# Second block of layer 1: shifted rows by DMA, unshifted rows in PSUM, and the rests of x later

**Trace summary.** How to read it: one execution, slowest core, us unless ns; L and a number is a source line. 1 busy time by engine, 2 the same in 40 slices (tenths; PEclk the granted TensorE clock), 3 DMA queues, 4 the chain that set the end, 5 groups by cost and what they waited for, 6 DMA issues and landing times.

```text
span 88.8 us, 1640 instructions; the slowest of 8 cores (87.7 to 88.8 us)
## 1 busy us (share of the span) xinstructions
PE 85.0 (96%) x498; PEld 64.6 (73%) x498; DVE 67.2 (76%) x216; ACT 51.6 (58%) x161; POOL 63.5 (72%) x72
## 2 busy tenths in 40 slices
PE   5999999999999999999999999999999999999980
PEld 5965355544788887887888888788788888878660
DVE  4429956775097997999798698699699868899521
ACT  3662569700688478288378658837828847921310
POOL 1288699999228988958867878886985896897000
PEclk9999999999999999999999999999999999999999
DMA  1989999999993000000000000000000000000010
GB/s 29 175 215 253 324 319 317 329 344 312 353 361 136 0 4 0 0 0 15 0 0 0 11 0 0 0 0 0 4 0 0 0 0 0 0 4 7 0 29 8
DMA packets 3521, 7.88 MB, mean 89 GB/s; under 512 B 682, under 2 KB 1130, under 8 KB 3384
## 3 DMA queue, kind: packets, MB, share of 16 engines
q1 hardware_dynamic: 3460, 7.69, 28.4%
q10 hardware_dynamic: 52, 0.08, 0.2%
HBM read 7.67 MB, written 0.10 MB: 88 GB/s over the span
## 4 chain that ended last, share of the span: by engine, by line
PE 91%; DVE 4%; ACT 2%; issue 1%; POOL 0%; DVEq 0%; POOLq 0%
PE vbank L298 9%; PE vbank L299 9%; PE vbank L300 9%; PE sbank L296 8%; PE sbank L295 8%; PE sbank L294 7%; PE Sbank L268 7%; PE l1bank L268 5%; PE vbank L322 5%; PE Sbank L316 3%; PE vbank L296 3%; PE vbank L295 3%; PE vbank L294 3%; PE l1bank L335 3%; PE vbank L335 2%; PE vbank L259 2%
## 5 line engine op out<-in xcount | busy, mean ns | idle before, releaser
L511 DVE SCALAR_TENSOR_TENSOR acc<-vbank,xcol,acc 128x128 f32<-128x128 f32 x168 | 46.0, 343 | 6.4 <-PE vbank L300 6.0
L410 ACT ACTIVATE prod<-sbank,xcol 128x128 f32<-128x128 f32 x128 | 36.4, 370 | 16.6 <-PE sbank L296 16.4
L575 POOL TENSOR_TENSOR prod<-prod,prod 128x512 f32<-128x512 f32 x24 | 31.1, 1294 | 6.9 <-ACT prod L410 3.9
L298 PE MATMUL vbank<-w1h,x1l 128*128 128x512 f32 (+1 forms) x37 | 15.6, 420 | 0.0
L299 PE MATMUL vbank<-w1h,x1h 128*128 128x512 f32 (+1 forms) x37 | 14.1, 380 | 0.0
L300 PE MATMUL vbank<-w1l,x1h 128*128 128x512 f32 (+1 forms) x37 | 14.1, 380 | 0.0
L565 POOL TENSOR_TENSOR w1l<-w1raw,w1h 128x512 fp32r<-128x512 f32 (+1 forms) x10 | 12.1, 1259 | 0.7 <-ACT w1h L366 0.7
L294 PE MATMUL sbank<-w1h,x1h 128*128 128x512 f32 x29 | 11.7, 404 | 0.0
L296 PE MATMUL sbank<-w1h,x1l 128*128 128x512 f32 x29 | 11.4, 393 | 0.0
L295 PE MATMUL sbank<-w1l,x1h 128*128 128x512 f32 x29 | 11.4, 392 | 0.0
L588 POOL TENSOR_TENSOR prod<-prod,acc 128x256 f32<-128x256 f32 x7 | 5.2, 738 | 4.7 <-DVE acc L511 4.7
(11 more groups left out here) (66 smaller groups left out, 110.3 us busy)
## 6 DMA issues: line engine op xcount, KB each, us to landing
w1raw<-w SPq DMA_DIRECT2D x9, 256.0 KB, 7.7
w2raw<-w SPq DMA_DIRECT2D x4, 512.0 KB, 13.7
xd<-xdiag SPq DMA_DIRECT2D x1, 1280.0 KB, 11.8
w0pair<-w SPq DMA_DIRECT2D x3, 256.0 KB, 5.8
w2raw<-w SPq DMA_DIRECT2D x1, 448.0 KB, 15.9
w1raw<-w SPq DMA_DIRECT2D x1, 192.0 KB, 8.5
xcol<-xcols SPq DMA_DIRECT2D x1, 156.0 KB, 8.9
w0pair<-w SPq DMA_DIRECT2D x1, 128.0 KB, 2.7
```

The source lines that it names most:

```text
L298: pe.matmul(out, l, wh, start=True, stop=False)
L410: op = act.activation(out[:, e * M:(e + 1) * M], sbank[k % RING][:, e * M:(e + 1) * M], ACT.Copy, scale=xcol[:, j * F + f + e:j * F + f + ...
L511: op = dve.scalar_tensor_tensor(a, src, x, a, ALU.mult, ALU.add)
L575: pool.tensor_tensor(p[:, :], o[:, :], p[:, :], ALU.add).then_inc(adds_done[j], 1)
```

**Starting point.**

| | before |
|---|---|
| time, median of 3 runs (lowest to highest) | 90.99 us (90.81 to 102.18) |
| profiled execution: its own time | 90.54 us |
| profiled execution: span of the slowest core | 88.8 us |
| spans of the eight cores | 87.7 to 88.8 us |
| TensorE matmul busy | 85.0 us, 96% |
| VectorE, ScalarE, GpSimd busy | 67.2, 51.6, 63.5 us |
| chain that ended last, on TensorE | 91% |
| DMA | 7.88 MB, of which 7.69 MB on the queue of SyncE |

**Task.**

```python
r_inputs: (512, 39, 16); f0: (39*39, 128); f1, f2: (128*39, 128)
x0 = xk = inputs
for W in (f0, f1, f2):
    z = jnp.einsum('bfd,bgd->bfgd', x0, xk).reshape(b, f * g, d)
    cur = jnp.einsum('bpd,pm->bmd', z, W)
    outs.append(cur)
    xk = cur
return jnp.sum(jnp.concatenate(outs, axis=1), axis=-1)
```

**Change tried.** For the second block of columns the host passes the shifted rows as an input, `xshift`, and a DMA in four parts puts them where the products go, in `z`. VectorE multiplies them in place by the unshifted rows, which stay in their PSUM bank. The parts are queued between the pieces of `w1`, and `xcol` comes ahead of the last three pieces. The first block takes its shifts from four banks; its unshifted rows and those of the second block have a bank each. The rests of the second half of x are made behind the fifth product, not the second. The order of ScalarE's work on `w1` and `x1` changes a little.

```diff
--- before.py
+++ after.py
@@ -62,9 +62,12 @@
 WARM, WARM_COLS = 40, 128
 
 
-SHIFTED = [(0, t) for t in range(-1, PT)] + [(1, t) for t in range(-1, PT)]
+SHIFTED = [(0, t) for t in range(-1, PT)] + [(1, -1)]
+Z1_PARTS = [(0, 2), (2, 4), (4, 6), (6, 7)]
+LOADS = ["w0", "w1", "w2", "z0", "w3", "z1", "w4", "z2", "w5", "z3", "w6", "xcol", "w7", "w8", "w9"]
 SHIFT_AT = {item: u for u, item in enumerate(SHIFTED)}
 AHEAD = 5
+NO_SHIFT = [(0, 3), (0, 4)]
 SEL_PARTS = [(-1, 0), (0, 1), (1, 4)]
 SEL_BY_ACT = (4, PT)
 SYM_AFTER = [[], [], [0, 1, 2, 3]]
@@ -92,7 +95,7 @@
     return F * min(SPT, SHIFTS - SPT * t)
 
 
-def cin(nc, xrows, xcols, xdiag, w0, w1, w2, y12t, y3):
+def cin(nc, xrows, xshift, xcols, xdiag, w0, w1, w2, y12t, y3):
     with ExitStack() as ctx:
         def sb(name, shape, dt=F32):
             return ctx.enter_context(nc.sbuf_tensor(name, shape, dt))
@@ -107,7 +110,7 @@
         xrow = sb("xrow", [F, SEL + N])
         xhl = sb("xhl", [ROWS_HL, N], F32R)
         sel = sb("sel", [ROWS_HL, PT + 1, ROWS], F32R)
-        base = sb("base", [ROWS, N])
+        base = sb("base", [ROWS, BW])
         z = sb("z", [ROWS, PT, N])
         w0pair = sb("w0pair", [P, PT, 2, M])
         w0sym = sb("w0sym", [ROWS, PT, M])
@@ -141,7 +144,8 @@
         Sbanks = [[l1bank if j in (0, 2) else Sbank, sbank[1]] for j in range(TILES)]
         y3bank = [l1bank, vbank[0]]
         l1out = [l1bank[:, :], Sbank[:, :]]
-        shift_banks = [vbank[0], sbank[0], vbank[1], sbank[1], vbank[2], sbank[2]]
+        shift_banks = [sbank[0], vbank[1], sbank[1], vbank[2]]
+        base_bank = [vbank[0], sbank[2]]
 
         zeros_ready = sem("zeros_ready")
         table_ready = sem("table_ready")
@@ -156,6 +160,7 @@
         w0_loaded = [sem(f"w0_loaded{i}") for i in range(len(W0_PARTS))]
         w1_loaded = [sem(f"w1_loaded{i}") for i in range(NG)]
         w2_loaded = [sem(f"w2_loaded{i}") for i in range(len(W2_LOADS))]
+        z1_loaded = [sem(f"z1_loaded{i}") for i in range(len(Z1_PARTS))]
         xcol_loaded = sem("xcol_loaded")
         xd_loaded = sem("xd_loaded")
         w0sym_ready = sem("w0sym_ready")
@@ -194,8 +199,13 @@
             f, n = PIECES[i]
             engine.dma_start(w1raw[:, cols(f, n)], w1[:, cols(f, n)]).then_inc(w1_loaded[i], 16)
 
+        def load_z1(engine, part):
+            t0, t1 = Z1_PARTS[part]
+            r = rows_of(t1 - 1)
+            engine.dma_start(z[0:r, t0:t1, BW:N], xshift[0:r, t0:t1, :]).then_inc(z1_loaded[part], 16)
+
         def shift_bank(k, t):
-            return shift_banks[SHIFT_AT[k, t] % len(shift_banks)]
+            return base_bank[k] if t < 0 else shift_banks[t % len(shift_banks)]
 
         def cols_of(k):
             return slice(k * BW, (k + 1) * BW)
@@ -220,9 +230,13 @@
             sp.dma_start(xrow[:, c0:c1], xrows[:, c0:c1]).then_inc(x_loaded[0], 16)
             for part, (t0, t1) in enumerate(W0_PARTS):
                 sp.dma_start(w0pair[:, t0:t1, :, :], w0[:, t0:t1, :, :]).then_inc(w0_loaded[part], 16)
-            for i in range(NG):
-                load_w1(sp, i)
-            sp.dma_start(xcol[:, :], xcols[:, :]).then_inc(xcol_loaded, 16)
+            for what in LOADS:
+                if what == "xcol":
+                    sp.dma_start(xcol[:, :], xcols[:, :]).then_inc(xcol_loaded, 16)
+                elif what[0] == "z":
+                    load_z1(sp, int(what[1]))
+                else:
+                    load_w1(sp, int(what[1]))
             sp.dma_start(xd[:, :], xdiag[:, :]).then_inc(xd_loaded, 16)
             for part, (i0, i1) in enumerate(W2_LOADS):
                 at = slice(PIECES[i0][0] * M, sum(PIECES[i1 - 1]) * M)
@@ -242,19 +256,14 @@
         def _(pe):
             def shift(k, t):
 
-                u = SHIFT_AT[k, t]
                 if t < 0:
                     pe.wait_ge(rest_ready, (k + 1) * HEADS // NB)
                 if k == 0 and t in [a for a, _ in SEL_PARTS]:
                     pe.wait_ge(sel_ready, 2 * ([a for a, _ in SEL_PARTS].index(t) + 1))
                 if (k, t) == (0, SEL_BY_ACT[0]):
                     pe.wait_ge(sel_act_ready, 2)
-                if u >= len(shift_banks):
-                    was = SHIFTED[u - len(shift_banks)]
-                    if was[1] < 0:
-                        pe.wait_ge(base_ready, was[0] + 1)
-                    else:
-                        pe.wait_ge(z_ready, was[0] * PT + was[1] + 1)
+                if t >= len(shift_banks):
+                    pe.wait_ge(z_ready, t - len(shift_banks) + 1)
                 r = rows_of(max(t, 0))
                 pe.matmul(shift_bank(k, t)[0:r, :], sel[:, t + 1, 0:r], xhl[:, cols_of(k)],
                           start=True, stop=True).then_inc(shift_full, 1)
@@ -345,7 +354,7 @@
             for k in range(NB):
                 for t in range(PT):
                     layer1(k, t)
-                    if todo:
+                    if todo and (k, t) not in NO_SHIFT:
                         shift(*todo.pop(0))
             for j, i in STEPS:
                 scores(j, i)
@@ -369,9 +378,9 @@
                 at = slice(part * HW, (part + 1) * HW)
                 act.activation(xhl[0:F, at], xrow[:, SEL + part * HW:SEL + (part + 1) * HW], ACT.Copy).then_inc(head_ready, 1)
 
-            def copy_base(k):
-                act.wait_ge(shift_full, SHIFT_AT[k, -1] + 1)
-                act.activation(base[:, cols_of(k)], shift_bank(k, -1)[0:ROWS, :], ACT.Copy).then_inc(base_ready, 1)
+            def copy_base():
+                act.wait_ge(shift_full, SHIFT_AT[0, -1] + 1)
+                act.activation(base[:, :], shift_bank(0, -1)[0:ROWS, :], ACT.Copy).then_inc(base_ready, 1)
 
             def head_x1(k):
                 act.wait_ge(l1_done, k + 1)
@@ -423,18 +432,15 @@
             act.wait_ge(gap_ready, 2)
             act.activation(sel_out(0, *SEL_BY_ACT), sel_in(*SEL_BY_ACT), ACT.Copy).then_inc(sel_act_ready, 1)
             act.activation(sel_out(REST_ROW, *SEL_BY_ACT), sel_in(*SEL_BY_ACT), ACT.Copy).then_inc(sel_act_ready, 1)
-            copy_base(0)
+            copy_base()
             act.wait_ge(x_loaded[1], 16)
             head_x(2)
             head_x(3)
-            for i in range(3):
-                head_w1(i)
-            copy_base(1)
-            for i in range(3, 8):
+            for i in range(4):
                 head_w1(i)
             head_x1(0)
-            head_w1(8)
-            head_w1(9)
+            for i in range(4, NG):
+                head_w1(i)
             head_x1(1)
             act.wait_ge(xcol_loaded, 16)
             for j, i in STEPS:
@@ -457,11 +463,19 @@
 
             def products(k, t):
                 r = rows_of(t)
-                if t == 0:
-                    dve.wait_ge(base_ready, k + 1)
-                dve.wait_ge(shift_full, SHIFT_AT[k, t] + 1)
-                dve.tensor_tensor(z[0:r, t, cols_of(k)], shift_bank(k, t)[0:r, :], base[0:r, cols_of(k)],
-                                  ALU.mult).then_inc(z_ready, 1)
+                if k:
+                    dve.wait_ge(z1_loaded[[t < t1 for _, t1 in Z1_PARTS].index(True)], 16)
+                    if t == 0:
+                        dve.wait_ge(shift_full, SHIFT_AT[k, -1] + 1)
+                    shifted = z[0:r, t, cols_of(k)]
+                    unshifted = shift_bank(k, -1)[0:r, :]
+                else:
+                    if t == 0:
+                        dve.wait_ge(base_ready, 1)
+                    dve.wait_ge(shift_full, SHIFT_AT[k, t] + 1)
+                    shifted = shift_bank(k, t)[0:r, :]
+                    unshifted = base[0:r, :]
+                dve.tensor_tensor(z[0:r, t, cols_of(k)], shifted, unshifted, ALU.mult).then_inc(z_ready, 1)
 
             def rest_x1(k):
                 dve.wait_ge(x1h_ready, k + 1)
@@ -527,16 +541,17 @@
             rest_x(0)
             rest_x(1)
             products(0, 0)
-            products(0, 1)
+            for t in range(1, 5):
+                products(0, t)
             dve.wait_ge(x_loaded[1], 16)
             rest_x(2)
             rest_x(3)
-            for t in range(2, PT):
+            for t in range(5, PT):
                 products(0, t)
-            for t in range(4):
+            for t in range(3):
                 products(1, t)
             rest_x1(0)
-            for t in range(4, PT):
+            for t in range(3, PT):
                 products(1, t)
             sum_y1(0)
             dve.wait_ge(xcol_loaded, 16)
@@ -616,7 +631,7 @@
                 fold(j)
 
 
-_INS = ["xrows", "xcols", "xdiag", "w0", "w1", "w2"]
+_INS = ["xrows", "xshift", "xcols", "xdiag", "w0", "w1", "w2"]
 
 
 def kernel(r_inputs, L0_rec_f0, L0_rec_f1, L0_rec_f2):
@@ -646,6 +661,10 @@
 
 
         rows = x.transpose(1, 0, 2).reshape(F, N)
+        moved = np.zeros((ROWS, PT, BW), x.dtype)
+        for s in range(SHIFTS):
+            at = F * (s % SPT)
+            moved[at:at + F, s // SPT, :] = np.roll(rows, -s, axis=0)[:, N - BW:]
```

(2 more changed lines are left out.)

**After the run.** New time over old: 1.0589, so slower.

| | before | after |
|---|---|---|
| time, median (lowest to highest) | 90.9 us (90.73 to 102.18), 4 runs | 96.53 us (95.54 to 97.45), 4 runs |
| ratio after to before, 95% interval | | 1.0589 [1.0474, 1.0704] |
| profiled execution: its own time, span | 90.54, 88.8 us | 95.54, 93.7 us |
| spans of the eight cores | 87.7 to 88.8 us | 91.0 to 93.7 us |
| TensorE matmul busy | 85.0 us, 96% | 87.1 us, 93% |

The kernel is slower by 5.6 us. The ratios compare fast executions alone: those in which a pair of cores is granted a TensorE clock of 0.81 for nearly the whole span (102.18 us is one of before) are left out, and so are those over 1.5% above the kernel's fastest (97.45 us is one of after). On a second chip the same kernel took 97.66 us against 90.97, 1.0713 [1.0664, 1.0761].

What follows compares the result with a forecast made beforehand. TensorE was taken to bound the kernel, before and after. Gains of 1.6 and 0.7 us, less about 0.3 and some 0.7, start the scores about 1.3 us earlier; 90.99 - 1.4 = 89.6 us, range 88.8 to 90.9.

Steps and rivals of the forecast that it cites:

- Step 1: Second block: removing seven shift matmuls of 0.23 us each from TensorE's chain gains 1.6 us.
- Step 2: First block: product 2 ahead of two rests of 1.29 us removes 0.7 us of wait; about 0.3 us comes back.
- Step 3: DMA queue: 1.6 MB of shifted rows at 0.87 us per 256 KB; late fifth product loses some 0.7 us.
- The slower side: DMA queue at two thirds of the forecast rate: last w1 piece lands at 30.1, kernel 94.0 us; chance slower 0.05.

**Why the prediction was wrong.**

The kernel went from 90.9 to 96.53 us where 89.6 was forecast, and from 90.97 to 97.66 on a second chip. The main cause is the way the shifted rows travel. They were loaded in 117 and 78 rows. Padding them to 128 rows, with the order of VectorE's work as before the change, took the kernel from 97.75 to 91.36 us on the second chip, against 90.97 for the kernel before. So the rows' shape is 6.4 of 6.8 us of loss there (6.0 of 6.5 if the runs with a pair of cores at a clock of 0.81 are left out), and 0.4 to 0.5 us stays.

- **Step 1, seven shift matmuls leave TensorE's path, 1.6 us: right.** With the four loads left out and all else of the change kept, the cores at full clock took 86.5 to 87.0 us, median 86.9, where those of the kernel before have a median of 88.6: 1.7 us less.
- **Step 2, the moved rests give 0.7 us: wrong.** The change has VectorE make the rests of the second half of x behind the fifth product and not behind the second, and the prediction counted the stop of TensorE ahead of the third product as a gain. That wait was read from one core, the slowest, where the two rests took 1.29 us. In six of the eight cores they took 0.75 to 0.81 us, and in core 4, for one, TensorE did not stop. With that move alone the cores at full clock took 87.9 to 89.3 us, median 88.3, some 0.3 us less than before. The sum also slipped by 0.1 us: the scores were to start 1.3 us earlier, and 1.4 was taken off.
- **Step 3, the shifted rows join the queue at its rate of 0.87 us per 256 KB: the step that failed.** The prediction took the rate of pieces with 128 rows for a transfer with 117. It foresaw the second part at 15.7 us and the third at 18.2; in the slowest core VectorE could start on them at 18.08 and 21.91. Padded to 128 rows they were there at 15.55 and 18.33 in a core at full clock, so the timetable was right for that shape. A part of rows and a piece of w1 together took 3.52 us and not 0.87 x (468 + 256) / 256 = 2.5. With 128 rows they took 2.0 to 2.7 us, with 15% more bytes of rows (1.84 MB for 1.60). Two things in the packets changed: packets of loads queued far behind appeared early, on three engines' worth of time, which leaves 13 = 117 / 9 for the rows; and the 2 KB packets took a median of 138 ns and not 84 (a mean of 140 and not about 103). The second makes most of the loss, as 26 packets on each of 13 engines are little more than 24 on each of 16. Why the packets are slower is not shown. What the padding proves is that it comes with the 117 rows and not with the bytes. "DMA: Bandwidth & Descriptors" in the Trainium skill, section "The descriptor swizzle", says that in a 128-partition transfer each engine writes one port of SBUF, so eight rows to a port, and nine rows per engine cannot keep to one. Engines sharing ports would fit the slower packets, but no run here shows ports.
- **Left out: what the wait does to TensorE's clock.** The prediction priced the wait as a wait. TensorE was busy for only 1.25 of 2 us around 17 us, and on four of eight cores the granted clock then fell to 0.50 (1.2 GHz) for some 7 us. Six layer-1 matmuls took 5.03 us, against 2.85 in a core whose clock stayed up: 2.2 us of a loss of 5.0 in the slowest core. For the kernel it was less in that execution, as a core that kept its clock and got its rows later took 93.3 us of the 93.7. The page "TensorE: Matmul & The Clock Gate" of the Trainium skill, section "HAM oscillation — how this bites in real kernels", says that waits for a transfer bring TensorE back to the half rate, and the trace agrees in part: the fall came behind waits of TensorE, and in the kernel before, where TensorE had no such waits for a transfer, the clock fell in no core. But four cores waited as long and kept their clock, so which wait brings it down is not shown.
- **The slower side.** The prediction named it (the queue at two thirds of its rate, 94.0 us, chance 0.05), and the queue did run at about 0.7 of it, as 2.5 / 3.52. But it put the harm in the last pieces of w1 and not in the rows themselves, and gave it a chance of 0.05. That its 94.0 us lies nearer to the measured time than its forecast is luck. Those pieces did not hold up TensorE: in the slowest core the first score matmul came straight behind layer 1.

The rest of the scheme would not have paid much either: padded, with the rests back, the kernel is at 1.0052 [1.0022, 1.0081] of before. The queue was full already (busy share about 1.0 up to 26 us), so the 1.6 to 1.8 MB of rows end in waits that eat the 1.6 us of TensorE's time: with the moved rests the cores at full clock took 87.6 to 89.5 us with padded rows and 86.5 to 87.0 with no transfer at all.

**What to carry to other kernels.**

The rate of a transfer hangs on its shape, as with 117 rows and 128 here: take it from a transfer with the same number of rows, and try 128 rows, padding if need be, for loads on the path. Before moving work from an engine to a DMA queue, look whether the queue is idle when the data is due; a full queue delays what is behind it as well. A wait on TensorE costs its core more than its length where the granted clock falls behind it, and a wait read in one core should be looked up in the others before it is counted as a gain.

**What the runs showed of the hardware.**

The granted clock of 0.81, between the two levels of 1.2 and 2.4 GHz, came in every run of some kernels and in few of others that differ little, and it dwarfed what was being tried. On one chip, with the kernel before at 0.81 in one run of seven, every run of four kernels with the moved rests had it in at least one pair of cores: 4 of 4 padded, 6 of 6 without the transfer, 4 of 4 with idle matmuls, 6 of 6 with only the rests moved; without the idle matmuls, a pair at 0.81 for most of the span needs 95 to 100 us where its neighbours need 86 to 90. In the profiled executions it mostly set in at 11 to 15 us and stayed for most of the span. But the change itself, with the same moved rests, had no core at it in its first four runs. On the other chip it had a pair of cores at it in one run of four, as had the change with the rests back, and the padded kernel with the rests back in none of seven. So the move is suspected, but not shown to be the cause: no run had the rests moved alone on the second chip, and in most cores of the kernel before TensorE had no stop there that the move could have taken away.

The page "TensorE: Matmul & The Clock Gate" of the Trainium skill, section "Seeing it yourself", in its note on the peak-current limiter, says that such a limit takes a whole die to 13/16 once three of its cores run dense matmuls. The level agrees (0.81), the extent does not: with the rests moved alone, cores 2 and 3 were at 0.83 over the span while cores 0 and 1 of the same die stayed at 1.0, and 15 of the 17 later runs of the kernel before, with all eight cores at work, had no core at it. The measurement decides.
